# Eight late weight folds moved into the last four steps of a routing

## The chip, the cores and the metric

The kernel runs on one core of one Trainium2 chip. The metric is the device time of one execution in microseconds (us). TensorE (PE) multiplies matrices, VectorE (DVE), ScalarE (ACT) and GpSimd (POOL) work on tiles, and SyncE (SP) and POOL issue DMA transfers. Each engine executes its instructions in program order and waits on semaphores for the others.

## The reference

Four blocks follow each other on 4,096 rows (2 sequences of 2,048) of 256 columns, all in float32. Each block adds its result to `x`:

```
x = x + attn_a(layernorm(x))      # linear attention, 8 heads
x = x + ffn(layernorm(x))         # dense branch + mixture of experts
x = x + attn_b(layernorm(x))      # causal softmax attention
x = x + ffn(layernorm(x))         # the same weights again
```

In `ffn` every row goes through a dense branch and through the two best of eight experts:

```
abel = gelu(xn @ abel_w + abel_b)
topw, topi = top_k(xn @ moe_gate_w + moe_gate_b, 2)
h  = gelu(einsum('bsd,edh->ebsh', xn, ew1) + eb1)
eo = einsum('ebsh,ehd->ebsd', h, ew2) + eb2
moe = sum over the two experts, weighted by softmax(topw)
for i in range(3): moe = moe @ expm(gens[i])
gate = sigmoid(concat(abel, moe) @ gc_w + gc_b)
return x + abel * (1 - gate) + moe * gate
```

The three rotations `expm(gens[i])` multiply every expert's result, so the kernel multiplies them into the second expert weights `ew2` instead.

## The kernel before, in words

**Stages.** `weights()` prepares constants and the rotation R. `context()` does the first half of `attn_a`. Then come, in one program per engine, `mixture(0)` (which also ends `attn_a`), `attention()` and `mixture(1)`. The rows are 32 tiles of 128, in 8 groups of 4 tiles (`NG = 8`, `GT = 4`).

**Folds.** Multiplying R into `ew2` is done in 16 half folds, two per expert. Eight are done in `context()`. The other eight (`LATE_FOLDS = 8`, experts 4 to 7) are done in `mixture(0)`, the only place where these exist. Late fold `n` has these steps:

- PE, `turn_late(n)`: four transposes of half an expert's `ew2` into PSUM bank 0 (listed at line L179, in the helper `turn_half`).
- ACT, `turned_late(n)`: copies bank 0 to `late_T`.
- PE, `fold_late(n)`: eight matmuls with R into a bank given by `fold_bank` (L186, in the helper `fold_half`).
- ACT, `folded_late(n)`: copies the result, rounded, back into `ew2`.
- DVE, `rest_late(n)`: what the rounding lost, result minus rounded (L1102), into one of two buffers `late_rest`.
- SP, `store_fold(n)`: stores that remainder in DRAM as `low2` (L1343).

`fold_late(n)` waits until the result before it in its bank was read by `rest_late`. `rest_late(n)` waits for the store of `n - 2`, which has the same buffer.

**The first routing.** PE runs steps `p` = 0 to 8. A step has, for group `p`: transposes of the normalised rows (`turn_rows`, L1492), the last products of `attn_a` for group `p + 3` (`attend`, L1541), the dense branch of group `p - 1` (`dense`, 16 matmuls of 256 columns at L1498), the router's logits (`route`, 16 matmuls of 8 columns, also L1498), and for group `p - 1` the places of its rows in the experts' lists (`rank`, from L1527). DVE runs, for each group `g`:

- `choose(g)`: the two best experts, from the logits (L1038 to L1062); `rank(g)` on PE waits for it
- `normalise(g + 2)` (ends with L1026) and `statistics(g + 4)` (adds the attention, L1012), where such groups exist
- `locate(g)`: from `rank(g)` the slot of each row (L1069 to L1074)
- from g = 4 on, some of the dense gates (`dense_gate`, four instructions at L1093 each): one at g = 4, one at g = 5, two at g = 6. The other four come after the tables, which follow the last step.

POOL takes each group's slots and scatters its rows to the experts' lists in DRAM, with eight indirect DMAs (L1294); ahead of some groups it also computes the square roots that `normalise` needs. SP stores residual and dense results (`spill`, L1323 and L1325), fetches remainder weights of experts (`fetch_weights`, L1332 and L1333; in `fetch_weights(e)` it first waits for that expert's dense gate), and pads the lists with zero rows (L1358).

**The expert loop** runs over 71 tiles of 128 slots. POOL issues the first fetches of rows (L1304) when all scatters and paddings have landed and the tables are there. PE starts a tile by transposing its rows (L1648), then up and down products at L1639 to L1641. Before the first tile PE waits for all late folds:

```
pe.wait_ge(bias_ok, 1)
if r == 0:
    pe.wait_ge(fold_ok, LATE_FOLDS)
```

**Where the late folds are before.** `ALONG = 3`. PE transposes half 0 at the end of step 5, folds 0 and 1 at the ends of steps 6 and 7, fold 2 after the last `rank`, and folds 3 to 7 after the bias matmuls (L1618), alternating banks 1 and 7. DVE subtracts 0 and 1 after the gates of g = 6 and 7, 2 to 5 between the last four gates, 6 and 7 after them.

Of the kernel before, what the change touches and what calls it, by code (L numbers as in the profile page):

```python
# [28 lines left out]
def build(nc, d, out):  # L29
# [23 lines left out]
    with ctx:  # L53
# [822 lines left out]
        def mixture(r):  # L876
# [52 lines left out]
            ALONG = 3  # L929
            fold_bank = lambda n: 7 if n >= ALONG and n % 2 else 1  # L930
# [156 lines left out]
            def vector(v):  # L1087
# [9 lines left out]
                def rest_late(n):  # L1097
# [4 lines left out]
                    v.tensor_tensor(late_rest[n % 2], bank[:, fold_bank(n), :].rearrange("p (h c) -> p h c", h=HH), ew2[:, hs, e, :],  # L1102
# [15 lines left out]
                for g in range(EARLY_GROUPS, NG):  # L1118
# [7 lines left out]
                    if r == 1 and g == EARLY_GROUPS:  # L1126
                        statistics(v, NG - 1)
                    if g > EARLY_GROUPS:
                        locate(v, g)
                    for p in LATE.get(g, ()):  # L1130
                        dense_gate(ORDER[p])
                    if r == 0 and g >= NG - 2:
                        rest_late(g - NG + 2)
# [31 lines left out]
                for p in range(NG // 2, NG):  # L1165
                    dense_gate(ORDER[p])
                    if r == 0:
                        rest_late(2 + p - NG // 2)
                for n in range(2 + NG // 2, LATE_FOLDS):
                    rest_late(n)  # L1170
# [147 lines left out]
            def sync(sp):  # L1318

                def spill(p):  # L1320
                    g = ORDER[p]
                    sp.wait_ge(res_ok, GT * (g + 1))
                    sp.dma_start(xs_out[g], xs[:, tiles(g), :].rearrange("p t c -> p (t c)")).then_inc(spilled[g % 4], 16)  # L1323
                    sp.wait_ge(gelu_ok, p + 1)
# [20 lines left out]
                for p in range(NG):  # L1345
# [4 lines left out]
                    if 0 <= p - (3 if r == 0 else 5) < EARLY:  # L1350
                        fetch_weights(p - (3 if r == 0 else 5))
                    if r == 0 and p >= NG - 2:
                        store_fold(p - NG + 2)
# [5 lines left out]
                for n in range(2, LATE_FOLDS):  # L1359
                    store_fold(n)  # L1360
# [56 lines left out]
            def scalar(act):  # L1417
# [5 lines left out]
                def folded_late(n):  # L1423
                    e, hs = half(FOLDS + n)
                    act.wait_ge(fold_Y, n + 1)
                    copy(act, f32r(ew2[:, hs, e, :]), bank[:, fold_bank(n), :].rearrange("p (h c) -> p h c", h=HH)).then_inc(fold_ok, 1)

                for p in range(NG + 1):
# [5 lines left out]
                    if p < NG and g >= EARLY_GROUPS:  # L1434
                        residual(act, g)
                        act.wait_ge(lg_ps, g + 1)
# [6 lines left out]
                    if r == 0 and p >= NG - ALONG:  # L1443
                        if p > NG - ALONG:
                            folded_late(p - NG + ALONG - 1)
                        turned_late(p - NG + ALONG)
# [5 lines left out]
                for n in range(ALONG, LATE_FOLDS):  # L1452
                    if n + 1 < LATE_FOLDS:
                        turned_late(n + 1)
# [839 lines left out]
```

## Time and profile before

| | |
|---|---|
| time, median of 3 runs | 1372.66 us (1369.7 to 1376.04) |
| the profiled execution: time | 1373.99 us |
| its span, first to last instruction | 1372.4 us |
| PE busy, share of the span | 1169.9 us, 85% |
| DVE / ACT / POOL busy | 862.4 / 495.5 / 414.3 us |
| mean granted clock of TensorE | 0.925 of full speed |

The profile shows one execution. The span is 1.6 us shorter than that execution's time. Times in the rows are us from the span's start. In a list of instructions in order of time a row has the start, the length, the engine, the line, the operation with output and input, and the count where like instructions are merged; in square brackets stands the engine's idle time before and what ended it. PEclk is the granted clock as a share of full speed, and the DMA share is the mean busy share of the 16 DMA engines.

### The profile page before, as it was taken

How to read it: one execution, taken by the hardware profiler on the slowest of the kernel's cores; microseconds unless marked ns; L12 is line 12 of the kernel's file. 1: busy time of each engine (PE TensorE's matmuls, PEld its weight loads, DVE VectorE, ACT ScalarE, POOL GpSimd, SP SyncE). 2: the span in 40 equal slices, each digit the busy share in tenths (PEclk: the TensorE clock that was granted, in tenths of full speed). 3: DMA queues.
4: the chain of work that ended last, by engine and by line, in shares of the span. 5: the costliest groups of instructions: out<-in, count | busy, mean ns of one | idle time of the engine just before them, and what ended most of it. 6: DMA issues, size and time to landing. Idle time of an engine off the chain costs nothing.

```text
span 1372.4 us, 26058 instructions
## 1 busy us (share of the span) xinstructions
PE 1169.9 (85%) x7280; PEld 1017.4 (74%) x7281; DVE 862.4 (63%) x2756; ACT 495.5 (36%) x967; POOL 414.3 (30%) x480
## 2 busy tenths in 40 slices
PE   6796876985899999983699989999991999999958
PEld 5663654884688899972588878888880889989947
DVE  6536675885556666664776658767556566666646
ACT  1011452452334444441233333344451334444435
POOL 3001110577234444440000000104555344444410
PEclk9898996797999999995899999999996999999979
DMA  9400121368663333325011011001258753433357
GB/s 299 150 0 8 62 112 74 120 211 278 196 216 93 90 106 89 93 79 188 0 48 47 1 47 48 1 1 54 106 211 257 242 196 106 135 108 100 113 185 246
DMA packets 75727, 161.73 MB, mean 118 GB/s; under 512 B 11302, under 2 KB 36594, under 8 KB 75642
## 3 DMA queue, kind: packets, MB, share of 16 engines
q1 hardware_dynamic: 55082, 105.45, 22.2%
q0 software_dynamic: 19776, 54.45, 13.1%
q8 instruction: 42, 0.69, 0.2%
q10 hardware_dynamic: 784, 0.79, 0.2%
q14 instruction: 43, 0.35, 0.1%
HBM read 88.92 MB, written 71.73 MB: 117 GB/s over the span
## 4 chain that ended last, share of the span: by engine, by line
PE 64%; DVE 6%; DMA 4%; issue 4%; ACT 2%; POOL 2%; SPq 1%; POOLq 0%; DVEq 0%; ACTq 0%
PE bank L2095 17%; PE bank L1639 9%; PE bank L1640 9%; PE bank L1641 8%; PE bank L1498 5%; PE bank L1665 4%; PE bank L1718 2%; PE bank L1648 2%; PE bank L2153 2%; DMA xh<-slots_in 2%; PE bank L186 1%; PE bank L1541 1%; DMA ew<-high 1%; DVE work L1878 1%; DVE xs L1865 1%
## 5 line engine op out<-in xcount | busy, mean ns | idle before, releaser
L1639 PE MATMUL bank<-ew,rows 128*128 x852 | 298.4, 350 | 4.8 <-DVE rows L1178 2.4
L1640 PE MATMUL bank<-low_in,rows 128*128 x852 | 273.3, 321 | 0.0
L1641 PE MATMUL bank<-ew,rows 128*128 x852 | 272.6, 320 | 0.0
L1315 POOL DMA_INDIRECT results<-xh x142 | 142.2, 1001 | 293.2 <-DVE xh L1206 275.0
L1639 PEld LDWEIGHTS bank<-ew,rows 128*128 128x128 f32 x852 | 161.9, 190 | 15.5 <-issue 8.6
L1641 PEld LDWEIGHTS bank<-ew,rows 128*128 128x128 f32 x852 | 161.6, 190 | 12.0
L1640 PEld LDWEIGHTS bank<-low_in,rows 128*128 128x128 f32 x852 | 162.5, 191 | 5.9
L1465 ACT ACTIVATE xh<-bank 128x512 f32<-128x512 f32 x142 | 85.1, 599 | 219.0 <-PE bank L1641 219.0
L1215 DVE TENSOR_TENSOR rows<-bank,rows 128x512 fp32r<-128x512 f32 x142 | 98.2, 692 | 95.6 <-ACT rows L198 87.0
L1294 POOL DMA_INDIRECT slots_in<-xh,work x120 | 119.0, 992 | 80.7 <-DVE work L1074 47.0
L634 POOL TENSOR_TENSOR work<-work,mhalf 128x8 f32<-128x8 f32 (+1 forms) x22 | 38.8, 1762 | 324.3 <-DVE work L627 324.2
L2095 PE MATMUL bank<-values,shares 128*128 128x256 f32 x816 | 111.0, 287 | 2.0 <-DVE shares L1903 1.9
L198 ACT ACTIVATE rows<-bank 128x512 fp32r<-128x512 f32 x142 | 85.1, 599 | 74.2 <-PE bank L1665 73.2
L2095 PE MATMUL bank<-keys,queries 128*128 128x512 f32 (+2 forms) x480 | 106.5, 374 | 0.0
L2095 PEld LDWEIGHTS bank<-values,shares 128*128 128x128 f32 x816 | 101.2, 189 | 4.3 <-DVE shares L1903 3.6
L1498 PE MATMUL bank<-abw,work 128*128 128x256 f32 (+1 forms) x512 | 96.7, 339 | 5.3 <-ACT ab L1441 3.2
L1498 PEld LDWEIGHTS bank<-abw,work 128*128 128x128 f32 x512 | 86.5, 210 | 16.1 <-issue 4.7
L2095 PEld LDWEIGHTS bank<-keys,queries 128*128 128x128 f32 x480 | 84.9, 193 | 13.4
L1199 DVE TENSOR_TENSOR xh<-bank,work 128x256 f32<-128x256 f32 x142 | 60.4, 425 | 50.8 <-issue 48.5
L1304 POOL DMA_DIRECT2D xh<-slots_in x142 | 78.7, 554 | 30.6 <-issue 29.7
L1665 PE MATMUL bank<-ident,xh 128*128 128x128 f32 x568 | 86.1, 274 | 0.7 <-ACT xh L1465 0.7
L1648 PE MATMUL bank<-ident,xh 128*128 128x128 f32 x284 | 55.0, 275 | 33.6 <-DMA xh<-slots_in 32.7
(334 smaller groups left out, 2041.2 us busy)
## 6 DMA issues: line engine op xcount, KB each, us to landing
xh<-slots_in POOLq DMA_DIRECT2D x142, 129.0 KB, 2.6
low_in<-low SPq DMA_DIRECT2D x32, 512.0 KB
xh<-results SPq DMA_DIRECT2D x14, 1032.0 KB, 5.4
residual<-xs SPq DMA_DIRECT2D x16, 512.0 KB, 5.3
dense<-ab SPq DMA_DIRECT2D x16, 512.0 KB, 3.8
xs<-residual SPq DMA_DIRECT2D x16, 512.0 KB, 4.4
ab<-dense SPq DMA_DIRECT2D x9, 512.0 KB, 5.7
xs<-in_L_attn_a_x_dram SPq DMA_DIRECT2D x4, 1024.0 KB
```

Of the source, the lines that this page charges most:

```text
L198: return eng.activation(o, i, ACT.Copy, scale=scale)
L1215: v.tensor_tensor(f32r(q[:, 1]), bank[:, 4 + k % 2, :], q[:, 0], ALU.subtract).then_inc(hidT_ok, 1)
L1294: pool.indirect_dma_start(out=xg, out_offset=bass.IndirectOffsetOnAxis(ap=slot[:, k, t:t + 1], axis=0), in_=place[h][:, t - h * GT, :], in ...
L1315: pool.indirect_dma_start(out=yg, out_offset=bass.IndirectOffsetOnAxis(ap=back[j % RING], axis=0), in_=yr[j % RING], in_offset=None).then_ ...
L1465: act.activation(hid[k % 2], bank[:, 2 + k % 2, :], ACT.Gelu).then_inc(hid_ok, 1)
L1498: last = pe.matmul(o, of[:, c, t * P:(t + 1) * P], abw[:, c, some], start=(c == 0), stop=(c == KC - 1))
L1639: pe.matmul(o, hi, f32r(high(c)), start=(c == 0), stop=False)
L1640: pe.matmul(o, hi, f32r(low(c)), start=False, stop=False)
L1641: last = pe.matmul(o, lo, f32r(high(c)), start=False, stop=(stop and c == chunks[-1]))
L1648: last = pe.transpose(bank[:, k % 2, c * P:(c + 1) * P], xr[k % RING][:, c * P:(c + 1) * P], ident[:])
L1665: last = pe.transpose(bank[:, 4 + k % 2, c * P:(c + 1) * P], hid[k % 2][:, c * P:(c + 1) * P], ident[:])
L2095: last = pe.matmul(o, f32r(left(x)), f32r(right(y)), start=(start and q == 0), stop=(stop and q == 2), skip_group_check=True)
```

## The change

All eight late folds go into steps 4 to 8 of the first routing, two to a step, and all into bank 1. The transposes of half 0 are at the end of step 4. In each later step the first fold of the pair, and the transposes of the next half, stand on PE between the step's own transposes and `dense`; the second fold and the next transposes stand after `rank`. On DVE the subtractions of a step stand after `choose(g)`, `normalise` and `statistics`, and ahead of `locate(g)`. Fold 7 is after the last `rank`, its subtraction after the last gates. On SP two stores go between the two spills of steps 5, 6 and 7, the last two follow the paddings, and the second early fetch of weights moves from step 4 to step 5. `mixture(1)` keeps its order.

```diff
-            ALONG = 3
-            fold_bank = lambda n: 7 if n >= ALONG and n % 2 else 1
+            ALONG = NG // 2
+            assert r == 1 or LATE_FOLDS == 2 * ALONG
...
                         statistics(v, NG - 1)
+                    if r == 0 and g > ALONG:
+                        rest_late(2 * (g - ALONG) - 1)
+                    if r == 0 and g >= ALONG:
+                        rest_late(2 * (g - ALONG))
                     if g > EARLY_GROUPS:
                         locate(v, g)
                     for p in LATE.get(g, ()):
                         dense_gate(ORDER[p])
-                    if r == 0 and g >= NG - 2:
-                        rest_late(g - NG + 2)
...
                 for p in range(NG // 2, NG):
                     dense_gate(ORDER[p])
-                    if r == 0:
-                        rest_late(2 + p - NG // 2)
-                for n in range(2 + NG // 2, LATE_FOLDS):
-                    rest_late(n)
+                if r == 0:
+                    rest_late(LATE_FOLDS - 1)
...
                     sp.dma_start(xs_out[g], xs[:, tiles(g), :].rearrange("p t c -> p (t c)")).then_inc(spilled[g % 4], 16)
+                    if r == 0 and p > ALONG:
+                        store_fold(2 * (p - ALONG - 1))
+                        store_fold(2 * (p - ALONG) - 1)
                     sp.wait_ge(gelu_ok, p + 1)
...
                     spill(p)
-                    if 0 <= p - (3 if r == 0 else 5) < EARLY:
-                        fetch_weights(p - (3 if r == 0 else 5))
-                    if r == 0 and p >= NG - 2:
-                        store_fold(p - NG + 2)
+                    if p in ((3, 5) if r == 0 else (5, 6)):
+                        fetch_weights(int(p > (3 if r == 0 else 5)))
...
-                for n in range(2, LATE_FOLDS):
-                    store_fold(n)
+                if r == 0:
+                    for n in range(LATE_FOLDS - 2, LATE_FOLDS):
+                        store_fold(n)
...
                         residual(act, g)
+                    if r == 0 and p > ALONG:
+                        folded_late(2 * (p - ALONG - 1))
+                        turned_late(2 * (p - ALONG) - 1)
+                    if p < NG and g >= EARLY_GROUPS:
                         act.wait_ge(lg_ps, g + 1)
...
-                    if r == 0 and p >= NG - ALONG:
-                        if p > NG - ALONG:
-                            folded_late(p - NG + ALONG - 1)
-                        turned_late(p - NG + ALONG)
+                    if r == 0 and p > ALONG:
+                        folded_late(2 * (p - ALONG) - 1)
+                    if r == 0 and ALONG <= p < NG:
+                        turned_late(2 * (p - ALONG))
...
                     pe.wait_ge(fold_TS, n + 1)
-                    if n > ALONG:
-
-                        pe.wait_ge(rest_ok, n - 1)
-                    else:
-                        after(pe, rest_ok, n)
-                    if fold_bank(n) == 7:
-                        pe.wait_ge(pos_ok, NG)
-                    fold_half(pe, fold_bank(n), late_T, late_R).then_inc(fold_Y, 1)
+                    after(pe, rest_ok, n)
+                    fold_half(pe, 1, late_T, late_R).then_inc(fold_Y, 1)
...
                         attend(p + 3)
+                    if r == 0 and p > ALONG:
+                        fold_late(2 * (p - ALONG - 1))
+                        turn_late(2 * (p - ALONG) - 1)
                     if p >= 2:
                         dense(p - 1)
...
-                    if r == 0 and p == NG - ALONG:
+                    if r == 0 and p == ALONG:
                         pe.wait_ge(x1_ok, 2 * NG)
                         pe.wait_ge(turning_ld, 16)
                         turn_late(0)
-                    if r == 0 and NG - ALONG < p < NG:
-                        fold_late(p - NG + ALONG - 1)
-                        turn_late(p - NG + ALONG)
+                    if r == 0 and ALONG < p < NG:
+                        fold_late(2 * (p - ALONG) - 1)
+                        turn_late(2 * (p - ALONG))
...
                 if r == 0:
-                    fold_late(ALONG - 1)
-                    turn_late(ALONG)
+                    fold_late(LATE_FOLDS - 1)
...
-                for n in range(ALONG, LATE_FOLDS):
-                    if n + 1 < LATE_FOLDS:
-                        turn_late(n + 1)
-                    fold_late(n)
                 pe.wait_ge(bias_ok, 1)
```

## Rows read from the trace of the kernel before

**Rows 1.** The page, section 4: shares of the chain that ended last.

```profile
PE 64%; DVE 6%; DMA 4%; issue 4%; ACT 2%; POOL 2%; SPq 1%; POOLq 0%; DVEq 0%; ACTq 0%
```

**Rows 2.** Instructions in time order, PE (start us, us, operation, idle before).

```profile
303.01 1.97 PE L186 MATMUL bank<-work 128*128 128x256 f32 x8
...
304.82 0.60 PE L179 MATMUL bank<-ident,ew 128*128 128x128 f32 x4
...
306.13 5.30 PE L1498 MATMUL bank<-abw,work 128*128 128x256 f32 x32
...
317.02 3.75 PE L186 MATMUL bank<-work 128*128 128x256 f32 x8 [5.46 <-DVE work L1102]
...
320.56 1.06 PE L179 MATMUL bank<-ident,ew 128*128 128x128 f32 x4
...
321.41 4.44 PE L1498 MATMUL bank<-abw,work 128*128 128x256 f32 x16
...
325.69 0.18 PE L1527 MATMUL bank<-work,tri 128*128 128x32 bf16 x1
...
356.26 0.41 PE L1648 MATMUL bank<-ident,xh 128*128 128x128 f32 x2 [0.73 <-issue]
```

**Rows 3.** Instructions in time order, POOL: scatters and first fetch.

```profile
252.91 1.19 POOL L1294 DMA_INDIRECT slots_in<-xh,work  x1 [5.02 <-DVE work L1074]
...
334.20 0.96 POOL L1294 DMA_INDIRECT slots_in<-xh,work  x1 [0.30 <-issue]
...
348.12 0.59 POOL L1304 DMA_DIRECT2D xh<-slots_in  x1 [3.81 <-issue]
```

**Rows 4.** Line L1304, the fetch of expert rows: issue to landing.

```profile
DMA to landing us min/median/max: 2.4/2.6/6.9
```

**Rows 5.** Instructions in time order, VectorE (DVE).

```profile
251.78 0.17 DVE L1074 CAST work<-work 128x8 int32<-128x8 f32 x1
...
294.40 0.18 DVE L1069 TENSOR_TENSOR work<-bank,ebase 128x32 f32<-128x32 f32 x1
...
300.63 1.48 DVE L1026 TENSOR_SCALAR xh<-xs,work 128x256 f32<-128x256 f32 x4
...
303.19 0.19 DVE L1069 TENSOR_TENSOR work<-bank,ebase 128x32 f32<-128x32 f32 x1 [1.08 <-PE bank L1532]
...
308.82 0.17 DVE L1062 TENSOR_TENSOR work<-work 128x8 bf16<-128x8 bf16 x1
...
311.66 0.19 DVE L1069 TENSOR_TENSOR work<-bank,ebase 128x32 f32<-128x32 f32 x1 [2.67 <-PE bank L1532]
...
316.18 0.69 DVE L1102 TENSOR_TENSOR work<-bank,ew 128x512 f32<-128x512 f32 x1
...
319.83 0.17 DVE L1062 TENSOR_TENSOR work<-work 128x8 bf16<-128x8 bf16 x1
...
326.07 0.19 DVE L1069 TENSOR_TENSOR work<-bank,ebase 128x32 f32<-128x32 f32 x1 [6.07 <-PE bank L1611]
...
326.81 0.17 DVE L1074 CAST work<-work 128x8 int32<-128x8 f32 x1
...
334.94 0.42 DVE L1093 SCALAR_TENSOR_TENSOR work<-ab,gcw 128x256 bf16<-128x256 f32 x1
```

**Rows 6.** Busy time by stretch (us; PEclk; DMA share; GB/s).

```profile
303.00:305.00 2.00, 2.00 (x16) 1.75 (x14) 1.64 (x9) 1.11 (x2) 1.43 (x2) 1.00 1.02 416
305.26:317.02 11.76, 6.30 (x48) 5.82 (x46) 8.19 (x44) 4.94 (x9) 9.02 (x10) 0.82 1.02 326
317.02:320.56 3.54, 3.54 (x9) 2.72 (x9) 2.60 (x16) 0.00 (x0) 2.62 (x4) 0.50 1.01 343
321.41:325.80 4.39, 4.39 (x22) 3.65 (x22) 0.00 (x0) 0.60 (x1) 3.35 (x4) 0.81 0.81 295
```

**Rows 7.** Instructions in time order, SP's queue: the paddings.

```profile
329.44 8.55 SPq L1358 DMA_DIRECT2D slots_in<-zero  x8
```

**Rows 8.** Line L1323, the spills of xs: issue to landing.

```profile
DMA to landing us min/median/max: 2.6/5.3/12.4
```

More of the change, by code:

```diff
@@ L1101, in rest_late @@
                     after(v, late_st[n % 2], 16 * (n // 2))
-                    v.tensor_tensor(late_rest[n % 2], bank[:, fold_bank(n), :].rearrange("p (h c) -> p h c", h=HH), ew2[:, hs, e, :],
+                    v.tensor_tensor(late_rest[n % 2], bank[:, 1, :].rearrange("p (h c) -> p h c", h=HH), ew2[:, hs, e, :],
                                     ALU.subtract).then_inc(rest_ok, 1)
@@ L1425, in folded_late @@
                     act.wait_ge(fold_Y, n + 1)
-                    copy(act, f32r(ew2[:, hs, e, :]), bank[:, fold_bank(n), :].rearrange("p (h c) -> p h c", h=HH)).then_inc(fold_ok, 1)
+                    copy(act, f32r(ew2[:, hs, e, :]), bank[:, 1, :].rearrange("p (h c) -> p h c", h=HH)).then_inc(fold_ok, 1)
                 for p in range(NG + 1):
@@ L1451, in scalar @@
                 copy(act, bias.rearrange("p e c -> p (e c)"), psum(2, 4)).then_inc(bias_ok, 1)
-                for n in range(ALONG, LATE_FOLDS):
-                    if n + 1 < LATE_FOLDS:
-                        turned_late(n + 1)
-                    folded_late(n)
                 def high_x(j, k):
@@ L1619, in tensor @@
                 last.then_inc(bias_ps, 1)
-                for n in range(ALONG, LATE_FOLDS):
-                    if n + 1 < LATE_FOLDS:
-                        turn_late(n + 1)
-                    fold_late(n)
                 pe.wait_ge(bias_ok, 1)
```

## The prediction

> **What bounds the kernel now.** I read the page first. Its chain that ended last belongs to PE for almost two thirds [rows 1], spread over stages with different limits, so the share does not say what the stretch around the late folds is worth. For that I went through the instructions of each engine in order of time, from the first routing to the first expert tile.
>
> PE [rows 2] works through the routing's last steps, with folds 0 and 1 among them, until 325.69 us. Then come the rest of the eight folds, and straight after them, at 356.26, the transposes of the first expert tile. From there on the expert loop runs, so what counts is when those transposes can start.
>
> POOL [rows 3] is a second chain that ends only a little earlier. It issues eight scatters for each group of tiles, the last group from 334.20 on, and when all have landed it issues the first fetch of expert rows, at 348.12. Such a fetch takes 2.6 us to land [rows 4], so the rows are there at 350.7 and wait 5.5 us for PE. That is all that PE's folds cost now: were they free, the loop could start 5.5 us earlier and no more.
>
> VectorE [rows 5] feeds POOL. It runs `locate` of group 7 at 326.07 and has the slots at 326.98 (326.81 + 0.17). POOL takes them at 334.20, since it is still busy with the group before, so the slots of this group have about 7 us to spare; a later slot than that moves POOL, and POOL moves the loop.
>
> **The change part by part.** Arithmetic stays: eight times four transposes, eight matmuls, two copies on ScalarE, one subtraction on VectorE, one store. The removed tail is worth 5.5 us, with POOL's fetch as the next bound. The rest is what the new places cost that bound.
>
> *Order on the engines.* From step 5 on, `fold_late(2k)` stands on PE between the transposes and `dense`, and all folds now use bank 1, so it waits for `rest_late(2k - 1)`. For k = 1 to 3 that subtraction stands on VectorE behind `choose(g)` and `normalise(g + 2)` (where there is one), and `locate(g)` comes after it. Queued behind the waiting fold on PE are the transposes of the next half, `dense`, `route` and `rank`; `locate(g)` waits for that `rank`; and the next `choose` waits behind `locate` and the dense gates. So in steps 6, 7 and 8 the two engines take turns instead of working side by side. Before, PE ran `dense`, `route` and `rank` of a step while VectorE chose.
>
> The first transposes, at the end of step 4, wait for the attention's last addition on VectorE; what they hold back on PE, step 5 with fold 0, has until VectorE comes to `rest_late(0)` at 294.40, so I cost that wait at nothing.
>
> *VectorE's share of a turn* [rows 5]. Turn A (`locate(4)`, one gate, `choose(5)`, `normalise(7)`): 294.40 to 302.11 (300.63 + 1.48), 7.71 us. Turn B (`locate(5)`, one gate, `choose(6)`): 303.19 to 308.99, 5.80. Turn C (`locate(6)`, two gates, `choose(7)`): 311.66 to 316.18 is 4.52, and 316.79 (316.18 + 0.61, to the next start) to 320.00 is 3.21, together 7.73. Each then has a subtraction of 0.69, and PE started 0.15 after its end (316.87 to 317.02): 0.84.
>
> *PE's share.* The trace has this very sequence once, after a PE wait of 5.46 us: fold at 317.02, transposes at 320.56, `dense` at 321.41, `rank` at 325.69 [rows 2]. That is 8.67 us. The clock in it was 0.50 of full speed (1.2 GHz) in the fold and 0.81 on average over `dense`, against 1.00 in the fold at 303.01, which had no wait ahead [rows 6]. `route` at full clock is 5.30 for `dense` and `route` together less `dense`, taken as two folds of 1.81 (303.01 to 304.82): 1.68. From `rank` to `locate` it is 0.38 (325.69 to 326.07). In the new order PE stands still for some 4 to 6 us ahead of folds 2, 4 and 6: VectorE's turn of 6.6 to 8.6 us, less one fold, its transposes and the next row transposes, about 3 us. I therefore take 8.67 for each of the three. Bounds: at full clock throughout 1.81 + 0.60 + 3.62 = 6.03, which is 2.6 less; at half clock throughout `dense` takes 7.24 and `route` 3.36, which is 3.0 more in C and 4.6 more in A and B.
>
> *The sum.* `locate(4)` starts 0.61 later behind `rest_late(0)`, at 295.01. A: + 7.71 + 0.84 + 8.67 + 1.68 + 0.38 = 314.29 for `locate(5)`. B: + 5.80 + 0.84 + 8.67 + 1.68 + 0.38 = 331.66 for `locate(6)`. C, with no `route`: + 7.73 + 0.84 + 8.67 + 0.38 = 349.28 for `locate(7)`, which was at 326.07. Its slots are ready 0.91 later and POOL's first scatter follows 0.96 after (for group 0 the slots ended at 251.95, 251.78 + 0.17 [rows 5], and POOL, released by them, started at 252.91 [rows 3]): 351.15 instead of 334.20, so 16.95 late. The first fetch moves with it from 348.12 to 365.07 and lands at 367.7. PE's first expert transposes were at 356.26, so 16.95 lost less the 5.5 of the tail: **+11.4 us**. The profiled execution took 1373.99 us (span 1372.4), 1.3 above the median shown, so the time is about **1385 us**.
>
> *Covered at nothing.* VectorE's tables and the four late gates: 326.07 to the first of these gates at 334.94 is 8.87, with one subtraction of 0.61 in it; so 349.28 + 8.26, four gates of 1.84 (half of 4.52 less 0.84) and the last subtraction end at 365.6, 2 us ahead of the rows. SP's eight paddings are issued in 8.55 [rows 7], from about 352.0 (349.28 + 329.44 - 326.07, less 0.61) to 360.6; if they landed more than 4 us after issue, POOL would wait for them, and each us would add one. The weights of experts 0 and 1 are fetched one step later and are needed after 367. Folds 1, 3, 5, 7 follow `rank` and run while VectorE gates and chooses; if that cover were gone each would cost 1.8 to 3.5.
>
> *The stores.* SP now issues the store of fold 0 behind two weight fetches and three spills, of which the first fetch waits for gate 0, at 297.7 (295.01 + 0.82 + 1.84). With at most 1.07 for each of the five issues, a padding's [rows 7], the store starts by 303.0. `rest_late(2)` may only overwrite its buffer when it has landed, and has until 313.6 without moving `locate(5)`. The DMA engines are full here, 1.02 between 305 and 317 [rows 6]; a spill of twice the size took 5.3 us to land at the median and 12.4 at the slowest [rows 8], so the store lands between 308 and 315.4. By the median I cost it at nothing; the bound is 1.8 us. The Trainium skill (DMA: Bandwidth & Descriptors, section Issuing engines are not separate DMA queues) says that transfers started by any engine run on the same 16 DMA engines and interleave, which is a reason why a store set among POOL's scatters may land later than one at the old, emptier place; it speaks against the change. The trace agrees as far as it goes: spills, weight fetches and scatters together make up that 1.02.
>
> **The rivals.**
> - *The folds fit in.* PE's wait at `fold_late(2k)` takes only time that PE had idle (5.46 us at 317.02), `locate(7)` stays before 333, and POOL keeps its times. Then the loop starts when the rows land: 350.8 + 0.1, 5.4 us earlier, **1368.6**. For it: POOL's slack of 7 us, PE's idle time. Against it: the chain above is 23 us late, and each link is a wait in program order. It holds only if `locate(7)` moves by less than about 6 us. The Trainium skill (Perfetto Trace Analysis, section Optimization Strategy) says that where the most contended engine changes from one stretch to the next, interleaving the stretches may help; by that rule the time is this rival's. No row here shows such a gain from interleaving.
> - *PE keeps its clock.* Same chain, 2.6 us less in each turn, 7.8 in all: +3.6, **1377.6**. Against it: the half clock after 5.46 us of waiting.
> - *More than the chain.* Half clock to the end of every turn adds 4.6 + 4.6 + 3.0 = 12.2: +23.6, **1397.6**. Late stores or paddings add their lateness, 2 to 6 us: 1387 to 1391.
>
> **How the numbers follow.** The chain as summed, with a few us either way (1380 to 1392): 0.62. PE keeps its clock, or part of the turns overlap (1374 to 1380): 0.14. The folds fit in (1366 to 1373): 0.11. More than the chain (1392 to 1400): 0.13. The likeliest gives 1385. Range 1375 to 1396: it leaves out the gain and the upper half of the last case, with 0.18 between them. 0.5% is 6.9 us, about what a measurement of this kernel can tell from no change. Slower by more: nearly all of the first case and the last, 0.72. Faster by more needs 1.5 us beyond the gain that POOL leaves, 0.05. The rest, 0.23, lies within.
>
> **What the changed profile would show.** Right: PE waits of 4 to 6 us released by VectorE's subtraction ahead of folds 2, 4 and 6, at a granted clock of 0.50 behind them; `locate` at about 314, 332 and 349; gaps of 2, 7 and 7 us between POOL's groups of scatters, released by VectorE's slots; no fold left behind the bias matmuls; first expert transposes near 368, released by the fetch. Wrong: `locate(7)` before 333; POOL's scatters without gaps; first expert transposes waiting for a fold or for paddings.

## The result and the profile after

The changed kernel takes **1387.19 us** (median; 1382.96 to 1391.9), the kernel before 1372.17 (1368.56 to 1377.33): a ratio of 1.0105, 95% interval 1.0085 to 1.0125, or 15 us slower. 1385 was forecast, in a range of 1375 to 1396. The profiled execution took 1383.25 us with a span of 1381.6, at the quick end of the kernel's times. Another profiled execution of the same kernel (the first experiment) took 1385.45, span 1383.8, so both are shown where they differ. They took 9.3 and 11.5 us more than the profiled execution of the kernel before (1373.99), so that is how much of the 15 us the traces can show.

The shares of the chain that ended last hardly moved from [rows 1]:

```profile
PE 62%; DVE 7%; DMA 5%; issue 4%; POOL 2%; ACT 2%; SPq 1%; POOLq 0%; DVEq 0%; ACTq 0%
```

So the difference has to be sought in the stretch itself. PE of the changed kernel in time order, to be laid beside [rows 2]: L186 is a fold, L1500 `dense` and `route`, L1529 `rank`, L1642 the transposes of an expert tile, and the brackets are the wait ahead and what ended it.

```profile
303.34 3.61 PE L186 MATMUL bank<-work 128*128 128x256 f32 x8 [4.99 <-DVE work L1102]
...
307.27 5.30 PE L1500 MATMUL bank<-abw,work 128*128 128x256 f32 x32
312.43 0.18 PE L1529 MATMUL bank<-work,tri 128*128 128x32 bf16 x1
...
319.41 2.63 PE L186 MATMUL bank<-work 128*128 128x256 f32 x8 [3.57 <-DVE work L1102]
...
322.68 5.95 PE L1500 MATMUL bank<-abw,work 128*128 128x256 f32 x32
328.48 0.18 PE L1529 MATMUL bank<-work,tri 128*128 128x32 bf16 x1
...
337.74 3.59 PE L186 MATMUL bank<-work 128*128 128x256 f32 x8 [6.72 <-DVE work L1102]
...
341.61 3.62 PE L1500 MATMUL bank<-abw,work 128*128 128x256 f32 x16
345.06 0.18 PE L1529 MATMUL bank<-work,tri 128*128 128x32 bf16 x1
...
365.13 0.66 PE L1642 MATMUL bank<-ident,xh 128*128 128x128 f32 x2 [17.07 <-DMA xh<-slots_in]
369.70 0.63 PE L1642 MATMUL bank<-ident,xh 128*128 128x128 f32 x2
373.15 0.38 PE L1642 MATMUL bank<-ident,xh 128*128 128x128 f32 x2
```

Three things are to be seen. Folds 2, 4 and 6 stand behind a wait for VectorE's subtraction of 4.99, 3.57 and 6.72 us, where before only one fold ahead of `dense` did. No fold is left behind the bias matmuls. And at the end PE stands still for 17 us, until the first rows land.

VectorE's end of the same turns, beside [rows 5]; L1069 is the first instruction of `locate`, L1102 the subtraction:

```profile
294.85 0.18 DVE L1069 TENSOR_TENSOR work<-bank,ebase 128x32 f32<-128x32 f32 x1
...
310.76 0.69 DVE L1102 TENSOR_TENSOR work<-bank,ew 128x512 f32<-128x512 f32 x1 [7.57 <-DMA low<-work]
...
312.73 0.19 DVE L1069 TENSOR_TENSOR work<-bank,ebase 128x32 f32<-128x32 f32 x1 [1.28 <-PE bank L1534]
...
326.38 0.69 DVE L1102 TENSOR_TENSOR work<-bank,ew 128x512 f32<-128x512 f32 x1 [7.12 <-DMA low<-work]
...
328.79 0.19 DVE L1069 TENSOR_TENSOR work<-bank,ebase 128x32 f32<-128x32 f32 x1 [1.72 <-PE bank L1534]
...
345.37 0.19 DVE L1069 TENSOR_TENSOR work<-bank,ebase 128x32 f32<-128x32 f32 x1 [2.68 <-PE bank L1610]
```

`locate` of groups 4 to 7 starts at 294.85, 312.73, 328.79 and 345.37; the last was at 326.07 before. Each of the last three is ended by PE's `rank`, though the subtraction just ahead of two of them had waited for a store.

POOL, beside [rows 3]: the first scatter of groups 5, 6 and 7, and the first fetch of expert rows.

```profile
314.42 0.96 POOL L1294 DMA_INDIRECT slots_in<-xh,work  x1 [1.81 <-DVE work L1074]
...
330.48 0.96 POOL L1294 DMA_INDIRECT slots_in<-xh,work  x1 [6.23 <-DVE work L1074]
...
347.06 1.02 POOL L1294 DMA_INDIRECT slots_in<-xh,work  x1 [6.63 <-DVE work L1074]
...
362.67 0.59 POOL L1304 DMA_DIRECT2D xh<-slots_in  x1 [5.05 <-issue]
```

Where POOL had run without a gap, it now waits 1.81, 6.23 and 6.63 us for the slots. Its fetch is 14.6 us later than before, and the loop follows it.

### The profile page after: what moved, and what is told of

The parts are those of the page before. It is cut to its first block, busy times and chain, and to the rows that moved or that the text cites. A ratio compares the mean times of both kernels' runs of the same rounds, so it can differ in the third digit from the quotient of the medians.

```text
span 1381.6 us, 26056 instructions
## 1 busy us (share of the span) xinstructions
PE 1167.6 (85%) x7280; PEld 1014.7 (73%) x7281; DVE 862.0 (62%) x2756; ACT 495.5 (36%) x967; POOL 413.0 (30%) x480
## 4 chain that ended last, share of the span: by engine, by line
PE 62%; DVE 7%; DMA 5%; issue 4%; POOL 2%; ACT 2%; SPq 1%; POOLq 0%; DVEq 0%; ACTq 0%
PE bank L2089 17%; PE bank L1633 9%; PE bank L1634 9%; PE bank L1635 8%; PE bank L1500 5%; PE bank L1659 4%; PE bank L1712 2%; PE bank L1642 2%; PE bank L2147 2%; DMA xh<-slots_in 2%; PE bank L1543 1%; POOL slots_in L1294 1%; DVE xh L1026 1%; PE bank L186 1%; DMA ew<-high 1%
## 5 line engine op out<-in xcount | busy, mean ns | idle before, releaser
L1500 PE MATMUL bank<-abw,work 128*128 128x256 f32 (+1 forms) x512 | 98.5, 343 | 5.0 <-ACT ab L1447 2.9
L1500 PEld LDWEIGHTS bank<-abw,work 128*128 128x128 f32 x512 | 87.9, 213 | 16.0 <-issue 4.3
L1642 PE MATMUL bank<-ident,xh 128*128 128x128 f32 x284 | 55.6, 278 | 47.9 <-DMA xh<-slots_in 47.8
L1642 PEld LDWEIGHTS bank<-ident,xh 128*128 128x128 f32 x284 | 38.6, 143 | 70.9 <-issue 48.6
L1304 POOL DMA_DIRECT2D xh<-slots_in x142 | 78.7, 554 | 27.4 <-issue 26.5
```

The costliest lines, as they stand in the source:

```text
L1304: pool.dma_start(xr[j % RING], xg[bass.ds(at, P), :]).then_inc(x_ld[j % RING], 16)
L1500: last = pe.matmul(o, of[:, c, t * P:(t + 1) * P], abw[:, c, some], start=(c == 0), stop=(c == KC - 1))
L1642: last = pe.transpose(bank[:, k % 2, c * P:(c + 1) * P], xr[k % RING][:, c * P:(c + 1) * P], ident[:])
```

## The experiments

Ratios are to the kernel before, measured beside each kernel; the changed kernel's is 1.0105.

| run | what it is | median us | ratio (95%) |
|---|---|---|---|
| `again` | the changed kernel | 1386.71 | 1.0118 (1.0097 to 1.0138) |
| `odd_first` | odd subtractions ahead of `choose` | 1375.78 | 1.0037 (1.0018 to 1.0056) |
| `odd_locate` | the same, even ones behind `locate` | 1377.21 | 1.0045 (1.003 to 1.0059) |
| `locate_first` | only even ones behind `locate` | 1386.72 | 1.0111 (1.0091 to 1.0132) |
| `late_fetch` | weights fetched later | 1387.55 | 1.0116 (1.0096 to 1.0135) |
| `all3` | `odd_locate` and `late_fetch` | 1376.03 | 1.0031 (1.0013 to 1.0049) |
| `pe_behind` | even folds behind `rank` on PE | 1374.16 | 1.0011 (0.9996 to 1.0027) |
| `warm` | PE kept busy ahead of folds 2, 4, 6 | 1381.98 | 1.0085 (1.0069 to 1.01) |
| `warm_loop` | PE kept busy ahead of the loop, 8 sets | 1385.83 | 1.0101 (1.0078 to 1.0124) |
| `warm_loop10` | the same, 10 sets | 1386.36 | 1.0093 (1.0074 to 1.0112) |
| `before_rest2` | kernel before, one subtraction earlier | 1371.29 | 0.999 (0.9978 to 1.0001) |
| `rest2_warm` | the same, PE kept busy ahead of the loop | 1370.48 | 0.9984 (0.997 to 0.9998) |

### Do the two engines take turns?

`odd_first` puts the subtraction that fold 2k waits for ahead of VectorE's `choose`, so that PE need not wait for VectorE's whole turn:

```
+                    if r == 0 and g > ALONG:
+                        rest_late(2 * (g - ALONG) - 1)
                     choose(v, g)
...
-                    if r == 0 and g > ALONG:
-                        rest_late(2 * (g - ALONG) - 1)
```

> rest_late(1), (3), (5) go ahead of choose(5), (6), (7) on VectorE, so that folds 2, 4, 6 on PE no longer wait for a choose. Turns theory: PE's waits of 5.0, 3.6 and 6.7 us ahead of these folds shrink to under 2 for fold 2, locate(5) is held only by the landing of store 0 (310.7 in the changed kernel's profile), POOL's gaps shrink from 1.8, 6.2, 6.6 to about 1, 3, 3, and the kernel is 6 to 8 us faster than the changed one, near 1380. If the stores do not hold it, it reaches the kernel before or 5 us less, 1367 to 1372. Rival (the loss lies in the stores alone, or behind the stretch): no change, 1385 to 1388.

It gives back 11 of the 15 us, more than the 6 to 8 expected if the stores held it and less than if they did not. The first expert transposes start at 358.01 instead of 365.13. What bounds the turns now is in VectorE's instructions of this run:

```profile
312.03 0.69 DVE L1102 TENSOR_TENSOR work<-bank,ew 128x512 f32<-128x512 f32 x1 [8.60 <-DMA low<-work]
312.64 0.18 DVE L1069 TENSOR_TENSOR work<-bank,ebase 128x32 f32<-128x32 f32 x1
...
325.73 0.69 DVE L1102 TENSOR_TENSOR work<-bank,ew 128x512 f32<-128x512 f32 x1 [4.80 <-DMA low<-work]
326.34 0.18 DVE L1069 TENSOR_TENSOR work<-bank,ebase 128x32 f32<-128x32 f32 x1
```

`locate` starts right behind a subtraction that waited for a store: once the turns are broken up, the stores come next in the chain.

`pe_behind` leaves VectorE's odd subtractions where the change put them and undoes TensorE's part (with ScalarE's copies of the same folds, and the even subtractions behind `locate`, as in `locate_first` below, which changes nothing by itself):

```
-                    if r == 0 and p > ALONG:
-                        fold_late(2 * (p - ALONG - 1))
-                        turn_late(2 * (p - ALONG) - 1)
                     if p >= 2:
                         dense(p - 1)
...
+                    if r == 0 and p > ALONG:
+                        fold_late(2 * (p - ALONG - 1))
+                        turn_late(2 * (p - ALONG) - 1)
                     if r == 0 and ALONG < p < NG:
                         fold_late(2 * (p - ALONG) - 1)
```

> Only TensorE's part of the change is undone in the first routing: folds 2k and their transposes stand behind dense, route and rank again (ScalarE's copies with them, and the even subtraction on VectorE behind locate, which by itself changed nothing); still two folds to a step, all in bank 1. My theory (the fold at the head of the step makes the two engines take turns): rank no longer waits for a subtraction, locate(7) comes at 330 to 342, set by TensorE's length of a step with two folds (0.87 + 2 x 1.81 + 2 x 0.44 + 5.16 + 0.1 = 10.6 us at full clock, two hand-offs of the bank of some 1.7 more), the first expert transposes at 351 to 361, the time 1368 to 1378, ratio 0.997 to 1.004. Rival (two folds to a step are too much for TensorE wherever they stand): locate(7) stays past 343 and the time at 1383 to 1390, ratio 1.008 to 1.013.

1374.16: still two folds to a step, still one bank, and no difference to the kernel before that this measures. The profiled execution took 1370.9, among the quickest of the twelve. PE of this run (L1528 is `rank`, L1641 the expert tile):

```profile
304.86 0.18 PE L1528 MATMUL bank<-work,tri 128*128 128x32 bf16 x1
...
312.58 3.75 PE L186 MATMUL bank<-work 128*128 128x256 f32 x8 [5.19 <-DVE work L1102]
...
322.78 0.18 PE L1528 MATMUL bank<-work,tri 128*128 128x32 bf16 x1
...
333.15 0.19 PE L1528 MATMUL bank<-work,tri 128*128 128x32 bf16 x1 [0.91 <-DVE work L1056]
...
354.48 0.66 PE L1641 MATMUL bank<-ident,xh 128*128 128x128 f32 x2 [13.76 <-DMA xh<-slots_in]
```

There is still a wait of 5.19 us for a subtraction, and a fold at half clock behind it. But `rank` of group 5 was issued at 304.86, ahead of both, and that of group 7 at 333.15 instead of 345.06. The wait did not go; what is queued behind it did. So the cost of the change is the place of the even folds at the head of PE's step, together with the late odd subtractions: either part undone returns most of it. The rival that two folds are too much for a step wherever they stand is out as the cause of the 15 us. They do make the steps longer: `rank` of group 7 comes 7.5 us later than the 325.69 of the kernel before, and the expert tiles start only 1.8 us ahead of its 356.26, so most of the 5.5 us that the tail was said to be worth is not gained.

### Are the stores, or VectorE's order behind them, part of it?

`locate_first` puts only the even subtractions, those that wait for a store, behind `locate`; `odd_locate` does that on top of `odd_first`:

```
-                    if r == 0 and g >= ALONG:
-                        rest_late(2 * (g - ALONG))
                     if g > EARLY_GROUPS:
                         locate(v, g)
+                    if r == 0 and g >= ALONG:
+                        rest_late(2 * (g - ALONG))
```

> rest_late(2), (4), (6) go behind locate(5), (6), (7) on VectorE, so that no locate can wait for a store. Stores theory: in most executions a store lands behind its rank, and the kernel gains the 4 to 6 us by which the median stands above the profiled execution, 1381 to 1383. Turns theory without late stores: a subtraction of 0.6 moves from PE's share of a turn into VectorE's, so 0 to 2 us slower, 1387 to 1389.

> Odd subtractions ahead of choose and even ones behind locate. Turns theory: locate no longer waits for a fold or a store; locate(5) about 306 instead of 312.6, but folds 3 and 5 wait longer for a subtraction that waits for a store, so locate(6) stays near 323 to 326 and locate(7) 334 to 338; POOL's gaps 0, 1 to 4 and 0 to 2; 2 to 6 us faster than odd_first, 1370 to 1374. Rival (the stores hold PE just the same): as odd_first, 1375 to 1377.

`odd_locate` missed: 1377.21, where 1370 to 1374 was expected, no better than `odd_first`. `locate` no longer waits for a subtraction, but folds 1, 3 and 5 on PE now wait 2.38, 3.49 and 1.76 us for the even subtractions behind it, and take 3.15, 3.75 and 3.34 us instead of 1.97.

`late_fetch` takes away what the stores queue behind and compete with: the weights of experts 0 and 1 are fetched later.

```
-                EARLY = 2
+                EARLY = 2 if r == 1 else 1
...
-                    if p in ((3, 5) if r == 0 else (5, 6)):
-                        fetch_weights(int(p > (3 if r == 0 else 5)))
+                    if r == 0 and p == NG - 2:
+                        fetch_weights(0)
+                    if r == 1 and p in (5, 6):
+                        fetch_weights(p - 5)
```

> Only SP's order differs from the changed kernel: the weights of expert 0 are fetched after the spills of step 6, those of expert 1 behind the first rows, so that no weight fetch runs ahead of stores 0 to 3. Stores theory: stores 0 and 2 land in 2 to 5 us instead of 7 to 10, VectorE's waits for them (7.6 and 7.1 us) shrink to under 2, but ahead of locate(5) and locate(6) these waits ended before rank came anyway, so the time changes by 0 to 2 us, 1385 to 1388. If stores do hold locate in the median execution: 1380 to 1383.

`locate_first` and `late_fetch` change nothing (1386.72, 1387.55). In `late_fetch` VectorE's subtraction of fold 2 no longer waits for a store but for the copy of the fold, 3.3 us earlier, and `locate` waits all the longer for `rank`:

```profile
307.46 0.69 DVE L1102 TENSOR_TENSOR work<-bank,ew 128x512 f32<-128x512 f32 x1 [4.57 <-ACT ew L198]
...
313.29 0.19 DVE L1069 TENSOR_TENSOR work<-bank,ebase 128x32 f32<-128x32 f32 x1 [5.14 <-PE bank L1536]
```

So the two waits of over 7 us for stores in the changed kernel are covered by PE's turn. The run also shows what made the stores slow, the fetch of weights ahead of them in SP's queue. The first lands in 4.5 us instead of 9.7, and the first store of step 7, which now stands behind such a fetch (issued at 333.49), in 10.5 instead of 4.2.

`all3` has `odd_locate` and `late_fetch` together.

> The order of odd_locate together with the later weight fetches of late_fetch. Turns and stores theory: nothing in steps 5 to 8 waits long, POOL scatters without gaps to 344 and fetches at 348, first expert transposes at 351, 5 us earlier than before, less 1.6 to 3.3 for a start of the loop at half clock: 1367 to 1370, ratio to the kernel before 0.997 to 0.999. Rival (stores are slow for another reason, the spills): as odd_locate.

It missed: 1376.03, no better than `odd_first`. The profiled execution took 1383.8, the slowest of the twelve, so its rows may show more waiting than most have. With the stores out of the way POOL still waits 1.73 and 4.87 us for the slots of groups 6 and 7, and PE shows what is left: folds 3 and 5, behind `rank`, wait 1.75 and 1.76 us for the even subtractions (now behind `locate`) and run at half clock (3.65 and 3.75 us, at 312.17 and 326.75). From there to the next `rank`, over the next fold and `dense`, PE waits for no more than 0.69 us at a time. So in this execution the length of PE's own step, with two folds of which some run at half clock, sets the pace: `rank` to `rank` takes 14.57 and 15.05 us (310.15, 324.72 and 339.77). `pe_behind`, with the stores left as they are, is 2 us lower, though the two intervals overlap. What holds the median execution of `all3` is not shown.

### What is the clock worth in the turns?

`warm` fills PE's waits ahead of folds 2, 4 and 6 with 2, 2 and 3 more sets of a fold's matmuls, whose results are unused:

```
                     after(pe, rest_ok, n)
+                    for _ in range({2: 2, 4: 2, 6: 3}.get(n, 0)):
+                        fold_half(pe, 0, late_T, late_R)
                     fold_half(pe, 1, late_T, late_R).then_inc(fold_Y, 1)
```

> Ahead of folds 2, 4 and 6 PE runs two, two and three more sets of eight fold matmuls into bank 0, whose values nothing reads, so that it does not stand still while it waits. Clock theory: folds 2, 4 and 6 run at a granted clock of 1.00, 1.81 us instead of 3.41, 2.42 and 3.43; with the transposes and dense behind them each turn is 1.6 us shorter, and the kernel 5 us faster than the changed one, 1382; more (8 us) if the median execution has longer stretches at half clock than the profiled one. Rival (the clock is no part of the loss): no change or 1 us slower, 1386 to 1389.

1381.98, about 5 us back, as expected; its interval and that of `again` overlap by 0.03%. Fold 2 now takes 1.99 us instead of 3.61:

```profile
303.11 1.99 PE L186 MATMUL bank<-work 128*128 128x256 f32 x8 [1.55 <-DVE work L1102]
...
310.54 0.18 PE L1529 MATMUL bank<-work,tri 128*128 128x32 bf16 x1
```

But `rank` at 310.54, 1.9 us ahead of the changed kernel's, is not used, for VectorE is still at the store:

```profile
313.24 0.69 DVE L1102 TENSOR_TENSOR work<-bank,ew 128x512 f32<-128x512 f32 x1 [10.19 <-DMA low<-work]
313.85 0.18 DVE L1069 TENSOR_TENSOR work<-bank,ebase 128x32 f32<-128x32 f32 x1
```

The profiled execution (1384.13) starts its expert tiles at 364.89, against 365.13 and 367.72 in the two of the changed kernel, so its rows show 0.2 to 2.8 of the 5 us. The half clock is thus a part of the loss, of a size that is only roughly known, and in the changed kernel's first profile the stores lie only 1.3 and 1.7 us under it.

### How does the loop start after 17 us of waiting?

`again` is the changed kernel once more.

> The changed kernel once more, for a second profile. All theories: ratio 1.010 +- 0.002 to the kernel before. The profiled execution of the changed kernel took 1383.25 us, 4 less than its median, so an execution nearer the median should show where these 4 us are. Turns theory with the clock: a PE wait ahead of folds 2, 4, 6 followed by more time at a granted clock of 0.50, locate(7) later than 345.4. Stores theory: a rest_late(2) or rest_late(4) that ends after its rank, so that locate starts behind a store. Loop theory: first expert transposes near 365 again and the loss behind them.

Its first transposes start at 367.72, the 11.4 us late that the sum gives. Two runs fill the wait ahead of the loop with more matmuls behind the bias matmuls, 8 sets in `warm_loop` and 10 in `warm_loop10`:

```
                 last.then_inc(bias_ps, 1)
+                if r == 0:
+                    for _ in range(10):
+                        fold_half(pe, 0, late_T, late_R)
```

> The changed kernel with eight more sets of fold matmuls into bank 0, read by nobody, behind the bias matmuls, so that PE does not stand still for 17 us ahead of the expert loop. Clock theory for the loop's start: the first two tiles take 3.1 and 3.3 us, as in the kernel before, instead of 4.6 and 3.5 to 4.7; 1.6 to 3.3 us less than the changed kernel, 1383.5 to 1385. Rival (the first tiles are slow for the late weights or rows): no change, 1386 to 1388.

> The changed kernel with ten further sets of a fold's matmuls (results unused) behind the bias matmuls, so that TensorE does not stand still before the rows of the first expert tile land. They end about 368.5 at 1.81 each, 0.7 us behind the landing. My theory (after the long wait the loop's first tiles run at half clock, a loss that the sum left out): the first two tiles start 3.1 and 3.3 us apart instead of 4.6 and 3.5 to 4.7, so the loop is 1.4 to 2.9 us ahead at its third tile, less the 0.7 that the last set is late; the time 1384 to 1386, ratio 1.008 to 1.011. Rival (the first tiles are slow because their weights or rows land late): the same 4.5 us for the first tile with TensorE waiting for a transfer, and 1387 to 1388.

With 8 sets PE still stood for 2.94 us before the rows landed, and the first tile took 4.50 us; that run decides nothing. Ten sets bridge the wait. The first tile in `again`, then the first two in `warm_loop10` (by stretch: length, busy time and count of each engine, granted clock of PE, DMA share, GB/s):

```profile
367.72:372.30 4.58, 3.38 (x8) 2.30 (x9) 0.71 (x3) 1.67 (x2) 1.09 (x2) 0.50 0.30 78
```

```profile
366.02:369.12 3.10, 1.90 (x9) 1.38 (x10) 0.71 (x3) 1.67 (x2) 0.91 (x3) 1.00 0.36 107
369.12:372.45 3.33, 2.52 (x14) 1.77 (x13) 1.40 (x4) 1.47 (x3) 0.33 (x1) 1.00 0.74 241
```

At 1.00 the tiles take 3.10 and 3.33 us, as in the kernel before; at 0.50 (1.2 GHz) the first takes 4.58. PE waits for no transfer in it, and 1.20 us for VectorE's rows as in the kernel before; its busy time, 3.38 us against 1.90, is the whole difference. The Trainium skill (TensorE: Matmul & The Clock Gate, section HAM oscillation — how this bites in real kernels) tells of waits for transfers that put TensorE back to its lower clock, so that the work behind them starts cold; these rows agree, 0.50 against 1.00. In the time of the whole kernel it is not resolved: 1386.36, with an interval that overlaps the changed kernel's.

Nor is it by the end of the loop. Some eleven tiles in, PE waits for rows again in all of these executions (2.24 us at 397.41 before, 1.96 at 407.29 in the first profile of the changed kernel, 2.47 at 412.84 in `again`), and the tiles around that wait take longer by different amounts. From the 16th tile to the last the lateness hardly changes: 8.24 us in the first profile (last tile at 614.42 against 606.18 before) and 13.95 in `again` (620.13), where it was 8.87 and 11.46 at the first tile. So in one execution the loss at the start was made good again, in the other it stayed.

### What is the tail of the kernel before worth?

The change was costed with 5.5 us gained by removing the tail. `before_rest2` takes that tail out without touching the routing: in the kernel before, the subtraction of fold 2 moves in among VectorE's tables, and the later ones one gate up.

```
                 v.tensor_copy(texp, texpf).then_inc(tables_ok, 1)
+                if r == 0:
+                    rest_late(2)
...
-                        rest_late(2 + p - NG // 2)
-                for n in range(2 + NG // 2, LATE_FOLDS):
+                        rest_late(3 + p - NG // 2)
+                for n in range(3 + NG // 2, LATE_FOLDS):
```

> The kernel before, with one move only: the subtraction of fold 2 stands in the middle of VectorE's tables (behind the table of experts) instead of behind the first late gate, and each later subtraction one gate earlier. In the kernel before TensorE's fold 3 waited until 337.48 for it. Theory (the tail of folds is worth 5.5 us there, and POOL's first fetch is the next bound): fold 3 starts at 331.5 to 332.5, the last fold ends by 351, the first expert transposes start at 350.7 to 351.5, released by the fetch, and the time falls by 4.5 to 5.5 us, to 1366.7 to 1367.7, ratio 0.996 to 0.997. Rival (ScalarE's copies and the hand-offs of the banks set the pace of the tail): the transposes stay at 353 to 356, ratio 0.998 to 1.000.

`rest2_warm` adds two further sets of matmuls behind the last fold:

```
                     fold_late(n)
+                if r == 0:
+                    for _ in range(2):
+                        fold_half(pe, 0, late_T, late_R)
                 pe.wait_ge(bias_ok, 1)
```

> The kernel before with its subtraction of fold 2 moved among the tables, as in the run ahead, and two further sets of a fold's matmuls (results unused, some 3.6 us) behind the last fold, which fill TensorE's wait of 3.40 us ahead of the first expert tile. Theory (there the loop began 5.6 us earlier, but its first two tiles took 4.34 and 3.85 us instead of 3.10 and 3.33, for the half clock after that wait): the first transposes start at 350.6 to 351.5, the next tiles 3.1 and 3.3 behind, so the third tile starts at 357.0 to 358.0 instead of 358.83, and the time falls by 1 to 1.8 us more, to 1369.5 to 1370.3, ratio 0.997 to 0.9985. Rival (what the loop gains at its start is lost later, at transfers): the same first tiles, but a time of 1371 to 1372.

PE of `before_rest2`: fold 3, fold 7, and three expert tiles.

```profile
332.21 1.97 PE L186 MATMUL bank<-work 128*128 128x256 f32 x8
...
345.25 1.99 PE L186 MATMUL bank<-work 128*128 128x256 f32 x8 [0.75 <-ACT work L198]
350.64 0.41 PE L1650 MATMUL bank<-ident,xh 128*128 128x128 f32 x2 [3.40 <-DMA xh<-slots_in]
...
354.98 0.63 PE L1650 MATMUL bank<-ident,xh 128*128 128x128 f32 x2
...
358.83 0.38 PE L1650 MATMUL bank<-ident,xh 128*128 128x128 f32 x2
```

The tiles of `rest2_warm`:

```profile
350.56 0.41 PE L1653 MATMUL bank<-ident,xh 128*128 128x128 f32 x2 [2.37 <-DMA xh<-slots_in]
354.29 0.63 PE L1653 MATMUL bank<-ident,xh 128*128 128x128 f32 x2
357.72 0.38 PE L1653 MATMUL bank<-ident,xh 128*128 128x128 f32 x2
```

The mechanism is as forecast: the tail ends early, the fetch releases the loop at 350.64, 5.6 us ahead of 356.26. The size is not. The third tile starts only 3.85 us earlier than the 362.68 of the kernel before, for PE now waits 3.40 us and the first tiles are slow; with the wait partly filled, 4.96 earlier. The medians fall by only 1.0 and 1.7 us. `rest2_warm` is the only version here whose interval stays below 1, by 0.02% at its edge: a gain of 0.16% that is barely told from none. Where the rest of those 4 to 5 us goes is open. In the profiled executions it is not lost in the loop: the last tile starts 3.3 and 7.1 us earlier (602.84 and 599.12 against 606.18). But their spans (1368.1 and 1362.7 against 1372.4) fall by more than the medians, and that of `rest2_warm` is of the quickest of its twelve, so they do not speak for the median.

## Why the prediction held, and where its terms were off

**The turns** were shown. The rows are the ones foretold: waits of 3.57 to 6.72 us (4 to 6 were named), gaps of 1.81, 6.23 and 6.63 on POOL (2, 7 and 7), `locate` of group 7 past 345, and either half of the dependence undone returns 11 to 13 of the 15 us. The half clock behind the waits came as foretold for folds 2 and 6, and in the first profile only in part for fold 4.

**VectorE's share** was right to 0.1 us in turns A and B (294.85 to the subtraction at 302.51 is 7.66, 312.73 to 318.57 is 5.84, against 7.71 and 5.80), and 0.4 too small in C (8.11).

**PE's share** was mis-sized. From fold to `rank` 10.35 was taken for A and B and 8.67 for C. The profiled execution has 9.09, 9.07 and 7.32, the other one 10.23, 10.17 and 7.30. The clock by stretch in the former says why:

```profile
303.34:306.75 3.41, 3.41 (x9) 2.59 (x10) 0.00 (x0) 0.00 (x0) 2.50 (x4) 0.52 1.03 419
307.30:312.40 5.10, 5.10 (x34) 4.69 (x33) 0.69 (x1) 0.77 (x2) 3.88 (x5) 1.00 0.96 355
319.41:321.83 2.42, 2.42 (x9) 1.92 (x9) 0.00 (x0) 0.00 (x0) 1.92 (x2) 0.74 0.98 358
322.70:328.50 5.80, 5.80 (x34) 5.20 (x34) 0.69 (x1) 0.60 (x1) 1.25 (x2) 0.89 0.59 211
...
341.60:345.10 3.50, 3.50 (x20) 3.00 (x19) 0.69 (x1) 0.85 (x2) 0.00 (x0) 1.00 0.00 0
```

In A and C the fold behind the wait runs at half clock, as taken, but `dense` behind it was at 1.00 again, where 0.81 had been carried over from the one example in [rows 6]. In B it was the other way round: the fold began at full clock behind a wait of 3.57 us and fell to half clock inside it (1.00 until 320.40, 0.50 from 321.00 on), and `dense` began at half clock and ended at full, 0.89 in all. In the other execution both folds had 0.50 and `dense` 0.88 and 0.89, close to the case that was summed. So turns A and B together differ by 2.2 us from one execution to the next, and one example could not give their size. Turn C was 1.4 us too long in the sum by both. `locate` of group 7 came at 345.37 and 348.21, against 349.28.

**From the last slots to the rows** the sum was too small: from the first scatter of group 7 to the first fetch 13.92 us before, 15.61 and 14.80 now. In the first profile 1.24 of the 1.69 us more are in POOL's wait behind its last scatter (5.05 against 3.81).

**The start of the loop** was a term left out. The sum moved the first transposes by 11.4 us and took the loop behind them as unchanged. But PE stands for 17 us ahead of it, and three tiles in, 1.6 us more are lost in one execution (365.13 to 373.15 is 8.02, against 6.42 from 356.26 to 362.68) and 2.9 in the other, of which the first had nothing left at the loop's end and the second 2.5. For the same reason the 5.5 us that the tail was said to be worth were too many: `before_rest2` has 3.85 of them three tiles into the loop. That the total lies within 2.2 us of the forecast is in part luck, as the errors have opposite signs. In `again` the first transposes are at 367.72, where the sum has 367.7, only because the first scatter of group 7 was 1.25 us early (349.90 against 351.15), the first fetch took 0.88 longer to follow and PE 0.4 longer to start. And the 11.4 us were added to an execution that lay 1.8 above the kernel's median: against that median 12.8 us were forecast and 15.0 measured.

**The stores** were costed at nothing with a bound of 1.8 us, by the thinnest margin of all. Line L1346, from issue to landing:

```profile
DMA to landing us min/median/max: 2.0/6.4/9.7
```

The subtraction that needed the first of them ran at 310.76; it had until 312.0 (312.73 less 0.69) before it would have moved `locate`. The margin held, and is gone as soon as anything else gets faster (`odd_first`, `warm`). The Trainium skill (DMA: Bandwidth & Descriptors, section Issuing engines are not separate DMA queues) was named as speaking against the change here: transfers of all issuers interleave. No run here tests that between issuers: what slowed the stores was the fetch of weights ahead of them, which SP issues too (`late_fetch`), and the time did not hang on these landings.

**The rivals.** The folds did not fit in: that needed `locate` of group 7 within 6 us of its old place, and it came 19 late. The Trainium skill's rule (Perfetto Trace Analysis, section Optimization Strategy) that interleaving stretches with different limits may help would have given that rival's time of 1368.6. The runs do not bear it out here: the interleaving as written cost 15 us, and in the order of `pe_behind` nothing that is measured, without a gain in either. PE did not keep its clock (0.52 and 0.74 in folds 2 and 4), and the half clock did not last to the end of every turn.

## What to carry to other kernels

Before work is put into an engine's idle time, ask what is queued behind it on that engine: a wait in program order holds back everything after it. Here the same folds cost 15 us ahead of `dense` and `rank` and nothing that could be measured behind them. And a stretch that starts earlier, but out of a wait, may hand part of the gain back through the clock, and a later wait may hide or return it, so follow a shift to the end of the loop, and in more than one execution, before it is counted.

## What the runs showed of the hardware

A wait of 1.73 us ahead of a fold was followed by the full clock in the kernel before (1.97 us, at 327.72) and one of 1.75 us by half clock in `all3` (3.65 us, at 312.17); behind waits of 3.57 and 3.56 us fold 4 began at full clock in one execution of the changed kernel and at half clock in the other. So the length of the wait just ahead does not foretell it. The four stores of 256 KB that followed a fetch of weights in SP's queue took 8.4 to 9.7 us to land in the changed kernel, at a DMA share of 1.03 and 0.95; the first of `late_fetch`, with no such fetch ahead, took 4.5 at a share of 1.00. So what stands ahead in the queue told more of the landing time than the share of busy DMA engines did.
